# New orders of loads, seeds, edge tiles and tail steps in a fused graph layer, and attention denominators made with nodes on the partitions

### What does this kernel compute?

```
xn = layernorm(x)                                # 512 nodes x 1024
# graph part: 8192 edges in three kinds (hh 256, oo 1280, ho 6656), sorted by dst
e  = relu([xn[src], xn[dst]] @ W_kind + b_kind)
logit = e @ W_a + b_a
alpha = softmax of logit over the edges of one dst
z_f   = segment_sum(alpha * xn[src], dst)
new   = relu([xn, z_f] @ W_node + b_node)        # hn for nodes 0..127, on for the others
# mix part: linear attention, 16 heads of 64
q, k  = elu(xn @ wq + bq) + 1, elu(xn @ wk + bk) + 1
kv    = einsum(k, xn @ wv + bv)
z     = 1 / (einsum(q, k.sum(nodes)) + 1e-8)     # 512 nodes x 16 heads: the denominators
mix   = (q @ kv * z) @ w_proj + b_proj
x     = x + new + mix
# ffn: layernorm, 8-bit activations, ternary weights, hidden size 128, gelu(exact)
x     = x + ffn(layernorm(x))
```

### Which lines change?

It touches five things. The queue that loads weights issues the second half of a chunk between the second and third store of a table chunk, and not after the fourth. ScalarE seeds the banks of the next chunk with their bias ahead of the split of the second weight half (chunks HHT0 to PR1), and not behind it. The edge tiles are spread otherwise over the half chunks. The denominators are made as 128 nodes by 32 columns (4 node tiles by 8 heads), inverted there, turned by four transposes to 8 by 512, and then split. In the tail, VectorE finishes row tiles 2 and 3 later in its list, the quantising of hidden tiles and the output steps change places, and ScalarE's last gelu goes one place forward.

```
-TILES = {HHT0: (1, 1), T5: (1, 3), HHB0: (3, 1), T6: (1, 3), HHT1: (3, 1), T7: (0, 3), HHB1: (3, 1), K0: (0, 3),
-         V0: (2, 2), K1: (3, 4), V1: (2, 3), Q0: (3, 4), Q1: (2, 3), HN0: (1, 1), ON0: (0, 1), PR0: (2, 3), PR1: (2, 2)}
+TILES = {HHT0: (2, 0), T5: (1, 3), HHB0: (3, 2), T6: (1, 1), HHT1: (4, 0), T7: (2, 4), HHB1: (2, 2), K0: (1, 1),
+         V0: (1, 2), K1: (4, 3), V1: (0, 6), Q0: (3, 4), Q1: (0, 3), HN0: (1, 1), ON0: (1, 0), PR0: (1, 3), PR1: (2, 4)}

-ATTEND = {(HN0, 1, 0): [(0, 0), (0, 1)], ...
-DEN8 = {(Q1, 1, 0): 0, (ON0, 0, 1): 1}
-KV_AT = {(K1, 0, 0): 0, (Q0, 0, 0): 1}
+ATTEND = {(HN0, 0, 0): [(0, 0), (0, 1)], ...
+DEN8 = {(Q1, 0, 3): 0, (ON0, 0, 1): 1}
+TURN_AT = {(HN0, 0, 0): 0, (ON0, 0, 2): 1}
+KV_AT = {(K1, 0, 0): 0, (Q0, 0, 1): 1}

 # queue of loads and stores
                 for m in range(MT):
+                    if m == 2:
+                        load_next(c + 2, 1)
                     store(m % 2, ...)
-            if c < ON1:
+            if c < ON1 and c not in TABLES:
                 load_next(c + 2, 1)

 # ScalarE
+            if HHT0 <= c < ON1:
+                seed(c, -1)
             if c < ON1:
                 hi_half(c + 1, 1)
...
-            seed(c, -1)
+            if c < HHT0 or c == ON1:
+                seed(c, -1)
...
         copy_qT(3)
+        gelu(3)
         copy_q2T(2)
-        gelu(3)
         copy_q2T(3)

 # VectorE
         def invert_den(a):
             dve.wait_ge(den8_psum, a + 1)
             if a:
+                dve.wait_ge(rz_psum, 1)
+            step(dve.tensor_scalar(z_nodes[:, :], bank[7][:, 0:8 * MT], 1e-8, None, ALU.add))
+            dve.reciprocal(z_nodes[:, :], z_nodes[:, :]).then_inc(rz_nodes, 1)
+
+        def split_den(a):
+            dve.wait_ge(rz_psum, a + 1)
+            if a:
                 dve.wait_ge(att_psum, 4)
-            step(dve.tensor_scalar(rz, bank[7][0:8, :], 1e-8, None, ALU.add))
-            step(dve.reciprocal(rz, rz))
+            step(dve.tensor_copy(rz, bank[7][0:8, :]))
             step(dve.tensor_copy(rz_hl[64:72, :], rz))
             dve.tensor_tensor(rz_hl[96:104, :], rz, f32(rz_hl[64:72, :]), ALU.subtract).then_inc(rz_done, 1)
...
                 invert_den(0)
                 for j in range(4):
                     add_kq("q", 1, j)
+                    if j == 1:
+                        split_den(0)
...
                 invert_den(1)
             edge_work(c, 1)
+            if c == ON0:
+                split_den(1)

 # VectorE, the tail
         quantise_in(1)
-        finish_rows(2)
         hidden(0)
         norm_hidden(0)
         round_in(1)
+        finish_rows(2)
         norm_in(2)
+        hidden(1)
+        quantise_in(2)
         quantise_hidden(0)
-        quantise_in(2)
-        hidden(1)
         norm_hidden(1)
         round_in(2)
+        mlp_out(0)
+        quantise_hidden(1)
         finish_rows(3)
-        quantise_hidden(1)
         norm_in(3)
-        mlp_out(0)
+        hidden(2)
         quantise_in(3)
-        hidden(2)
         norm_hidden(2)
         round_in(3)
         quantise_hidden(2)
-        mlp_out(1)
         hidden(3)
         norm_hidden(3)
+        mlp_out(1)
+        quantise_hidden(3)
         mlp_out(2)
-        quantise_hidden(3)
         mlp_out(3)

 # TensorE
-            for j in range(4):
-                pair = 4 * a + j
-                last = pe.matmul(bank[7][0:8, :], ks8[:, 8 * pair:8 * pair + 8], qT[a][:, j, :], start=j == 0, stop=j == 3)
+            for m in range(MT):
+                for j in range(4):
+                    pair = 4 * a + j
+                    last = pe.matmul(bank[7][:, 8 * m:8 * m + 8], qT[a][:, j, m * P:(m + 1) * P], ks8[:, 8 * pair:8 * pair + 8],
+                                     start=j == 0, stop=j == 3)
             last.then_inc(den8_psum, 1)
+
+        def turn_den(a):
+            pe.wait_ge(rz_nodes, a + 1)
+            for m in range(MT):
+                last = pe.transpose(bank[7][0:8, m * P:(m + 1) * P], z_nodes[:, 8 * m:8 * m + 8], ident[:, :])
+            last.then_inc(rz_psum, 1)
```

More of the change, by code:

```diff
@@ L69 @@
 RING = 3
-TILES = {HHT0: (1, 1), T5: (1, 3), HHB0: (3, 1), T6: (1, 3), HHT1: (3, 1), T7: (0, 3), HHB1: (3, 1), K0: (0, 3),
-         V0: (2, 2), K1: (3, 4), V1: (2, 3), Q0: (3, 4), Q1: (2, 3), HN0: (1, 1), ON0: (0, 1), PR0: (2, 3),
-         PR1: (2, 2)}
+TILES = {HHT0: (2, 0), T5: (1, 3), HHB0: (3, 2), T6: (1, 1), HHT1: (4, 0), T7: (2, 4), HHB1: (2, 2), K0: (1, 1), V0: (1, 2), K1: (4, 3), V1: (0, 6), Q0: (3, 4), Q1: (0, 3), HN0: (1, 1), ON0: (1, 0), PR0: (1, 3), PR1: (2, 4)}
 assert sum(map(sum, TILES.values())) == T_GATHERED
@@ L94 @@
        [("z", a, j) for a in range(2) for j in range(4)]
-ATTEND = {(HN0, 1, 0): [(0, 0), (0, 1)], (ON0, 0, 0): [(0, 2), (0, 3)], (ON0, 1, 0): [(1, 0), (1, 1)], (ON0, 1, 2): [(1, 2), (1, 3)]}
-DEN8 = {(Q1, 1, 0): 0, (ON0, 0, 1): 1}
-KV_AT = {(K1, 0, 0): 0, (Q0, 0, 0): 1}
+ATTEND = {(HN0, 0, 0): [(0, 0), (0, 1)], (ON0, 0, 0): [(0, 2), (0, 3)], (ON0, 1, 0): [(1, 0), (1, 1)], (ON0, 1, 2): [(1, 2), (1, 3)]}
+DEN8 = {(Q1, 0, 3): 0, (ON0, 0, 1): 1}
+TURN_AT = {(HN0, 0, 0): 0, (ON0, 0, 2): 1}
+KV_AT = {(K1, 0, 0): 0, (Q0, 0, 1): 1}
 MAX_AT = (PR1, 1, 2)
@@ L262, in build @@
     den = sb("den", [P, NB], F32)
+    z_nodes = sb("z_nodes", [P, 8 * MT], F32)
     rden = sb("rden", [P, NB], F32)
@@ L345, in build @@
     rz_done = sem("rz_done")
+    rz_nodes = sem("rz_nodes")
+    rz_psum = sem("rz_psum")
     att_psum = sem("att_psum")
@@ L1674, in chunk_product @@
                         den8(DEN8[c, h, i])
+                    if (c, h, i) in TURN_AT:
+                        turn_den(TURN_AT[c, h, i])
                     for a, j in ATTEND.get((c, h, i), ()):
```

### Where does the old version spend its time?

One profiled execution on the slowest core, in us unless ns is written; L12 is line 12 of the kernel. 1 busy time (PEld: TensorE's weight loads), 2 busy tenths in 40 slices (PEclk: granted clock), 3 DMA queues, 4 the chain that ended last, 5 costly groups with the idle time before them and its releaser, 6 DMA issues.

```text
span 687.4 us, 8270 instructions
## 1 busy us (share of the span) xinstructions
PE 613.1 (89%) x2772; PEld 463.3 (67%) x2774; DVE 519.0 (75%) x852; ACT 278.4 (40%) x440; POOL 214.0 (31%) x179
## 2 busy tenths in 40 slices
PE   3999999899896997999999996989999779998642
PEld 2888888688685886888888763558875217886321
DVE  7778934469794875979799797869767997567666
ACT  3234423343523425474654436534334665401202
POOL 3000124317473360637657552042000000232210
PEclk9999999999999898999999998999999999999785
DMA  8854375989999698679979995467782033986213
GB/s 325 334 185 130 134 273 186 355 314 340 416 383 403 215 373 319 234 280 385 411 250 399 350 319 179 175 226 268 235 290 95 7 118 118 315 267 171 42 35 119
DMA packets 44334, 171.43 MB, mean 249 GB/s; under 512 B 5508, under 2 KB 5892, under 8 KB 37124
## 3 DMA queue, kind: packets, MB, share of 16 engines
q1 hardware_dynamic: 19440, 86.19, 33.7%
q0 software_dynamic: 21744, 79.90, 33.0%
q10 hardware_dynamic: 3108, 4.81, 2.6%
HBM read 154.08 MB, written 16.80 MB: 249 GB/s over the span
## 4 chain that ended last, share of the span: by engine, by line
PE 60%; DVE 14%; DMA 10%; issue 9%; ACT 5%; DVEq 0%; SPq 0%; ACTq 0%
PE bank_low L1619 16%; PE bank_low L1621 16%; PE bank_low L1620 16%; DMA w_raw<-in_wt 5%; DMA edge_tables<-stage 3%; PE bank_low L1952 2%; DVE hot_src L1370 2%; PE bank_high L1619 2%; DVE w_lo L1007 2%; PE bank_high L1621 2%; PE bank_high L1620 2%; DVE gathered_rows L1186 1%; DVE hot_dst L1350 1%; DMA x_in<-in_x 1%; DVE gathered_rows L1192 1%
## 5 line engine op out<-in xcount | busy, mean ns | idle before, releaser
L1619 PE MATMUL bank_low<-w_hi,xT_hi 128*128 128x512 f32 x484 | 195.6, 404 | 19.2 <-ACT bank_low L740 16.7
L1620 PE MATMUL bank_low<-w_lo,xT_hi 128*128 128x512 f32 x484 | 192.0, 397 | 0.0
L1621 PE MATMUL bank_low<-w_hi,xT_lo 128*128 128x512 f32 x484 | 191.8, 396 | 0.0
L622 POOL DMA_INDIRECT gathered_rows<-edge_tables,src_row x68 | 98.3, 1446 | 190.4 <-DVE gathered_rows L1192 158.8
L1007 DVE TENSOR_TENSOR w_lo<-w_raw,w_hi 128x2048 fp32r<-128x2048 f32 x49 | 112.1, 2289 | 56.2 <-ACT w_hi L709 53.5
L709 ACT ACTIVATE w_hi<-w_raw 128x2048 fp32r<-128x2048 f32 x49 | 93.7, 1914 | 135.2 <-PE bank_low L1621 91.0
L1619 PEld LDWEIGHTS bank_low<-w_hi,xT_hi 128*128 128x128 f32 x484 | 93.3, 193 | 41.6 <-issue 16.8
L1621 PEld LDWEIGHTS bank_low<-w_hi,xT_lo 128*128 128x128 f32 x484 | 93.0, 192 | 20.2
L1620 PEld LDWEIGHTS bank_low<-w_lo,xT_hi 128*128 128x128 f32 x484 | 93.5, 193 | 19.1
L1192 DVE SCALAR_TENSOR_TENSOR gathered_rows<-gathered_rows,wa_bc 128x1024 f32<-128x1024 f32 x68 | 83.3, 1225 | 2.3
L1186 DVE TENSOR_TENSOR gathered_rows<-gathered_rows,gathered_dst 128x1024 f32<-128x1024 f32 x68 | 82.9, 1219 | 0.1
(11 more groups left out here) (299 smaller groups left out, 894.5 us busy)
## 6 DMA issues: line engine op xcount, KB each, us to landing
w_raw<-in_wt SPq DMA_DIRECT2D x54, 1024.0 KB
edge_tables<-stage SPq DMA_DIRECT2D x32, 256.0 KB
bias_bc<-in_bias_rows ACTq DMA_DIRECT2D x16, 256.0 KB
x_in<-in_x SPq DMA_DIRECT2D x4, 512.0 KB, 9.1
xn_scratch<-xn SPq DMA_DIRECT2D x4, 512.0 KB, 6.8
node_top<-stage SPq DMA_DIRECT2D x8, 256.0 KB
mix_out<-stage SPq DMA_DIRECT2D x8, 256.0 KB
xn_raw<-xn_scratch SPq DMA_DIRECT2D x4, 512.0 KB, 7.9
```

Of the source, the lines that this page charges most:

```text
L622: pool.indirect_dma_start(dest, None, table_d[0:nodes, :], bass.IndirectOffsetOnAxis(ap=index[:, t:t + 1].bitcast(U32), axis=0), compute_o ...
L1619: pe.matmul(dest, lh, rh, start=start and i == 0, stop=False, skip_group_check=True)
L1620: pe.matmul(dest, lh, rl, start=False, stop=False, skip_group_check=True)
L1621: last = pe.matmul(dest, ll, rh, start=False, stop=last_one, skip_group_check=True)
```

### How fast was the old version?

| | |
|---|---|
| median of 3 runs | 690.84 us |
| profiled execution, its own time | 689.17 us |
| its span | 687.4 us |
| TensorE busy | 613.1 us (89%) |
| VectorE busy | 519.0 us (75%) |
| ScalarE busy | 278.4 us (40%) |
| GpSimd busy | 214.0 us (31%) |
| memory traffic | 171.43 MB, mean 249 GB/s |

### What happened to the run time?

Change in run time: -4.7%.

The changed kernel takes 657.69 us (median of 4 runs, 655.98 to 661.24), the one before 690.47 us in the runs beside it: a ratio of 0.9529, 95% interval 0.9464 to 0.9594. That is 32.8 us less.

What follows compares the result with a forecast made beforehand. TensorE was taken to set the pace, busy for 613 of 687 us, with time gained where it waits. Table chunks 12, denominators 3 and tail 10 summed to 25 us off 690.8, about 666 us, between 656 and 679.

Steps and rivals of the forecast that it cites:

- The term that was mis-sized: Table and pair chunks, about 136 to 264 us: removing nearly all 16.7 us of bias waits gains 12 us, clock rise included.
- The fear that the transfers are the limit: Table stage: waits return as waits for weights; with attention stalled by as much as the tail saves, 694 us.
- two more tiles in the table chunks: Table and pair chunks: the new order gathers 27 tiles instead of 25, with transfers near their limit.
- The denominators, counted with the attention at 3 us: Denominators: a shorter VectorE chain feeding the attention, against 3.5 us of waits for qT, gains 3 us net.
- The forecast that VectorE saves 6 us: Denominators: the new form saves VectorE 6 us of a chain that feeds the attention.
- the reciprocal was put at 0.2 us: Denominators: reciprocal over 128x32 estimated by its 32 columns at 0.2 us, against 3.35 us over 8x512, twice.
- the one that called TensorE's trade about even: Denominators: TensorE trades 3.6 us of wide products for 16 narrow ones and four turns per half, about even.
- The tail, counted at 10 us: Tail: turning round the order of rounding and finishing and shortening the chain after the last product gains 10 us.
- the wait for q: Tail: TensorE's 5.1 us wait, as rounding row tile 1 stands behind finishing row tile 2; nothing else holds it.
- the slow product behind it: Tail: the product after the wait for q runs partly at 1.2 GHz; 2 us come back.
- 4 after the last product: Tail: the chain after the last product loses quantisation of hidden tile 1 and one output step, about 4 us.
- the long wait for q2T was to go: Tail: the about 4 us saved after the last product is most of the 9.3 us wait for q2T.

### Why was the prediction right, and where its sum was off?

The prediction was 666 us in a range of 656 to 679; the kernel took 657.7 us against 690.5. Direction and range held. The gain was 32.8 us where 25 were counted, and nearly all of the difference is one term, the stalls in the chunks that make tables and pair features. Two steps of the working also missed: what the new spread of VectorE's edge tiles was needed for, and what the narrow denominator products do to the clock.

**The main cause: TensorE no longer stalls in the table chunks, 20.5 of the 33.2 us of span.** Before, the copy of the next chunk's bias into its bank stood in ScalarE's list behind the split of a weight half, and that half's load stood in the load queue behind four table stores. Two orders were changed, and either is enough: in the kernel before, the early load alone brought this stretch from 171.6 to 150.5 us and the early bias copy alone to 154.8; the whole change makes it 151.1. Taken out of the changed kernel one at a time, they left it at 658.3 us without the early load and 658.5 without the early bias copy, against 657.7 with both. With both taken out at once it was not run. These stretches are single executions, and where nothing in this one was altered it still differed by 3.2 us; the gain is well clear of that.

**The term that was mis-sized.** The prediction counted 12 us for these chunks, the rise of the clock included. It erred twice. It put all 16.7 us of waits for the bias there, but one of the four, 5.1 us, stands ahead of ON0, a chunk of node weights in the attention. And it took the clock for little. TensorE was idle for 13.8 us of this stretch and is now idle for 0.6; beside those 13.2 us its busy time for the same work fell by 7.0 us, with a granted clock of 1.00 in place of 0.95. A stall between two dense stretches costs its own length and then a slower run. The 5.1 us wait shows it by itself. These are the kernel before in the stretch before it and in the stretch that holds it:

```profile
396.60:412.00 15.40, 15.40 (x61) 10.49 (x61) 15.20 (x18) 4.28 (x7) 9.70 (x8) 1.00 0.92 330
412.00:426.00 14.00, 8.89 (x25) 5.68 (x25) 10.22 (x12) 10.18 (x14) 1.55 (x1) 0.76 0.47 169
```

The clock is 1.00 in the first, where TensorE is busy without a gap, and 0.76 in the stretch with the stall, so TensorE ran part of it at 1.2 GHz. The Trainium skill ("TensorE: Matmul & The Clock Gate", What's actually happening) says that the throttled state is the default and that activity releases it; these two rows agree.

**The fear that the transfers are the limit.** It would have turned the stalls into waits for weights. It named a real edge, but the transfers were not the limit yet. They went from 349 GB/s between 136 and 258.6 us to 408 between 136 and 244.1, at a share of 1.02, and TensorE was busy for all of the 108.1 us. Waits for weights did not come in the changed kernel; with the late load they came to 2.3 us, and with the old denominators put back to 1.3 in these chunks and 2.7 in the attention.

**What the prediction did not see: the table stalls were cover for VectorE.** With either order changed alone, the first chunks of K and V (K0 and V0), right behind the table chunks, took 43.5 and 41.4 us in place of 32.8, because VectorE had five edge tiles in its list ahead of the additions that free ScalarE's two buffers. ScalarE waited 13.9 us for them with the early bias copy and 12.6 with the early load, and TensorE 8.0 and 6.3 us for the bias copies behind that. The kernel before has the same five tiles, but there VectorE was through them 10.4 us after the transpose of the targets inside K0, and with the early bias copy alone 18.9 us after it. The new spread has two tiles there, and the stretch stays at 33.1 us. The prediction counted the spread only as two more tiles in the table chunks. The changed kernel with the old spread takes 662.0 us: it loses 9.8 us in K0 and V0, and in the attention and on the way to the edge matrix it is 5.3 us shorter, for a reason that is not shown. That the change held this part, without which the two chunks would have taken back 9 to 11 us of what the stalls gave, is luck as far as the forecast goes.

**The denominators, counted with the attention at 3 us.** The stretch up to the last attention product gave 4.4 us and the next one took back 1.7, so the net of 2.7 fits. But the new denominators are not shown to be what gave it: with the old ones put back, the stretch from K0 to the last attention product was 0.9 us longer, which is less than two executions can differ by there. No part taken out alone brought the 4.4 us back; the stretch was 138.0 to 141.1 us without any one of them, 140.2 with all and 144.6 before. Which of them gave it is open. The forecast that VectorE saves 6 us was near: the addition, the reciprocal and the split took 5.1 us per half (0.68, 3.35, 0.42 and 0.68) and take 2.3 (0.19, 0.35, 0.68, 0.42 and 0.69), so 5.6 us for two; the reciprocal was put at 0.2 us and took 0.35. VectorE then waits for the turned rows, because the copy stands in its list ahead of the last two additions and the turn comes only after the first product of HN0. The tile view of rz, after:

```profile
its engine sat idle before it (us, times) until:
  PE bank_high L1869: 8.0, 2
who waited for it (us, times):
  PEld bank_high L1884: 2.2, 1
  PE bank_high L1884: 1.9, 1
```

It saved 5.6 us of work and idles 8.0. But TensorE's own wait for the split denominators was 1.9 us with the new form and 1.8 with the old one put back, so this idling is not shown to cost anything.

The step that missed is the one that called TensorE's trade about even. The products are even (3.60 us per half for the 8 wide passes, 3.63 for the 32 narrow ones), but what runs behind the narrow ones is slower. In the 4.4 us behind each of the two narrow blocks TensorE was busy without a gap at a granted clock of 0.61 and 0.63, and behind the wide blocks of the kernel before at 1.00. The first of each, after and before:

```profile
377.85:382.25 4.40, 4.40 (x14) 3.44 (x14) 4.37 (x7) 0.00 (x0) 3.39 (x4) 0.61 0.69 204
400.21:404.61 4.40, 4.40 (x20) 3.64 (x21) 4.37 (x5) 1.39 (x3) 3.48 (x4) 1.00 0.92 260
```

By the clocks behind the two narrow blocks some 3.3 us are lost (4.4 x 0.39 and 4.4 x 0.37), an estimate of the same size as the 3 us that were counted as gain. That it is the narrow form rests on the comparison: behind wide blocks the clock stayed at 1.00 in eight of eight cases over four kernels, and behind narrow ones it fell in five of eight. The kernel with the old denominators took 663.1 us in all, 5.4 us over the changed one. The traces put 0.9 us of that where the denominators act and 3.2 us in chunks ahead of them that were not altered, and the rest stays open.

**The tail, counted at 10 us, gave 11.0.** It took 59.4 to 60.5 us in all three kernels with the old order and 49.5 to 49.6 in all five with the new one. The counted parts were 5.1 us for the wait for q, 2 for the slow product behind it and 4 after the last product. From the first turn of q to the first product of the last row tile it is now 10.0 us in place of 16.0, because the rounding of row tile 1 no longer stands behind the finishing of row tile 2. The products of the last row tile, up to the transposes behind them, run from 614.7 to 630.07 us and before from 642.9 to 660.06, so 1.8 us less. After them 24.1 us remain in place of 27.3, so 3.2 us less. One step of the reasoning missed here: the long wait for q2T was to go, and it is still 6.8 us where it was 7.6. ScalarE's copy of q2T stands behind its scaling of row tile 3, and the chain to that scaling became shorter (it starts at 637.76 us, 7.7 us after the last product, and before at 671.00, 10.9 after), but the wait's place did not move. The rows of the changed kernel's tail, in order of time:

```profile
637.65 0.20 DVE L1519 TENSOR_SCALAR small<-small,wback 128x1 f32<-128x1 f32 x1
637.76 1.24 ACT L940 ACTIVATE hbuf<-hbuf,round_up,small 128x1024 f32<-128x1024 f32 x1 [2.98 <-DVE small L1518]
...
638.91 0.26 ACT L934 ACTIVATE q2T<-bank_high 128x128 bf16<-128x128 bf16 x1
...
639.22 1.04 PE L1963 MATMUL bank_high<-w2T,q2T 128*128 128x512 bf16 x2 [6.75 <-ACT q2T L934]
```

### What carries over to other kernels?

When a stall of the main engine is removed, ask of every other engine what work it did under that stall: here either of two small reorderings freed 17 to 21 us, and without a new spread of VectorE's work 9 to 11 us of it came back in the next two chunks. Place each wait by its own time before its total is put into a sum, and price a stall between dense matrix work at its length plus the slower run after it, here half as much again (13.2 us of idle time and 7.0 of slower work). When a faster instruction asks another engine for narrower products, look at the granted clock behind those products too: here VectorE saved 5.6 us of work, and the stretch was only 0.9 us shorter than with the old form.

### What did the runs show of the hardware that was not expected?

- The time of VectorE's reciprocal goes by the columns and not by the elements. 4,096 values took 3.35 us as 8 partitions by 512 columns and 0.35 us as 128 by 32, which is some 6.2 ns for each of the 480 columns less. The Trainium skill ("VectorE: DVE Perf Modes", Why `tensor_reduce` can't reduce along partition axis) has each of the 128 partition lanes as a pipeline of its own, and the two durations agree with that.
- Narrow fp32 products are no bargain. 8 wide passes (8 columns of weights, 512 moving) took 3.60 us and the 32 passes that replace them (128 columns of weights, 8 moving) 3.63 us, about 0.11 us each. Their weight loads took 187 to 193 ns each, against 86 to 90 for 8 columns of weights.
- A block of narrow products can bring TensorE's clock down with no idle time at all. Behind the 32 narrow passes the granted clock was 0.61 and 0.63 for 4.4 us of unbroken work; the 128x512 products then came every 0.43 us in place of every 0.23. It fell behind five of the eight narrow blocks in four kernels and behind none of eight wide ones. What decides between the five and the three is not shown.
- The transfers held 408 GB/s for 108 us with weights, table stores and gathered rows mixed. By the Trainium skill ("DMA: Bandwidth & Descriptors", Where 436 GB/s comes from) the ceiling of the ports is 435.2 GB/s, so these chunks are within 7% of it. The same section gives about 358 GB/s as a core's limit on the HBM side and says that this one binds for transfers between HBM and SBUF; with one core at work, 408 GB/s is what was measured here.
